# GpSimd's scatters and gathers of the second attention, paced by ScalarE's exponentials

**Profile.** How to read it: one execution, slowest core, us unless ns; L and a number is a source line. 1 busy time by engine, 2 the same in 40 slices (tenths; PEclk the granted TensorE clock), 3 DMA queues, 4 the chain that set the end, 5 groups by cost and what they waited for, 6 DMA issues and landing times. The chain is left out here.

```text
span 2129.1 us, 46951 instructions
## 1 busy us (share of the span) xinstructions
PE 1822.7 (86%) x15436; PEld 949.9 (45%) x15436; DVE 1386.4 (65%) x4246; ACT 1142.8 (54%) x2868; POOL 895.0 (42%) x1125
## 2 busy tenths in 40 slices
PE   7788878878658669999999999999999999499896
PEld 6456556555535413333333333333333333266554
DVE  4477877877721157777777677776778776233277
ACT  5555555555323217666666666666667666233221
POOL 0657888887620130244432444323443221300176
PEclk9789999999979859999999999999999999699999
DMA  3234322322568523434433244333343343144333
GB/s 101 89 124 154 115 94 88 113 97 80 178 193 238 158 85 106 115 85 120 128 103 117 76 121 126 104 119 83 117 123 110 111 118 80 38 166 161 112 109 99
DMA packets 147333, 247.66 MB, mean 116 GB/s; under 512 B 20868, under 2 KB 49556, under 8 KB 146596
## 3 DMA queue, kind: packets, MB, share of 16 engines
q1 hardware_dynamic: 138068, 220.80, 33.5%
q0 software_dynamic: 9072, 24.41, 4.1%
HBM read 198.16 MB, written 121.96 MB: 150 GB/s over the span
## 5 line engine op out<-in xcount | busy, mean ns | idle before, releaser
L1910 DVE CUSTOM_DVE_ANT_0 c_sums<-c_s,bias 128x512 f32<-128x512 f32 x1024 | 668.1, 686 | 253.5 <-PE c_s L1521 154.9
L1728 ACT ACTIVATE c_pT<-c_u 128x512 f32<-128x512 f32 x1024 | 556.4, 596 | 294.8 <-PE c_u L1539 245.6
L1539 PE MATMUL c_u<-spread_line,c_pick 128*32 128x512 bf16 x4096 | 318.8, 388 | 10.2 <-DMA spread_line<-tops_d 8.5
L1553 PE MATMUL c_o<-c_pT,c_vst 128*32 128x256 f32 x4096 | 314.2, 383 | 6.2 <-ACT c_pT L1728 5.0
L1521 PE MATMUL c_s<-c_kst,c_qst 64*128 64x512 bf16 x1024 | 230.4, 396 | 24.3 <-DVE c_tops L1910 19.0
L1529 PE MATMUL c_u<-c_qst,c_kst 64*128 64x512 bf16 x1024 | 211.8, 381 | 15.3 <-issue 7.9
L550 ACT ACTIVATE v<-a_bank,gain 128x64 f32<-128x64 f32 x768 | 166.0, 344 | 61.5 <-DVE vp L765 61.5
L1553 PEld LDWEIGHTS c_o<-c_pT,c_vst 128*32 128x32 f32 x4096 | 120.2, 110 | 123.4 <-issue 20.6
L403 PE MATMUL a_bank<-wv,xT 128*128 128x512 f32 x256 | 154.8, 692 | 19.0 <-ACT v L550 14.1
L613 POOL TENSOR_TENSOR q<-q,vp 128x1024 f32<-128x1024 f32 x48 | 125.0, 2603 | 84.6 <-DVE vp L765 83.1
L1539 PEld LDWEIGHTS c_u<-spread_line,c_pick 128*32 128x32 bf16 x4096 | 61.8, 94 | 202.9 <-issue 188.5
(11 more groups left out here) (271 smaller groups left out, 3006.2 us busy)
## 6 DMA issues: line engine op xcount, KB each, us to landing
xs_d<-in_zeros SPq DMA_DIRECT2D x16, 2048.0 KB, 10.4
zs_d<-in_zeros SPq DMA_DIRECT2D x16, 2048.0 KB, 11.0
spread_line<-tops_d SPq DMA_DIRECT2D x256, 64.0 KB
parts_d<-c_parts SPq DMA_DIRECT2D x32, 384.0 KB
c_kst<-parts_d SPq DMA_DIRECT2D x256, 48.0 KB
c_qst<-parts_d SPq DMA_DIRECT2D x256, 48.0 KB
d_w<-in_wd SPq DMA_DIRECT2D x24, 384.0 KB, 3.2
b_w<-in_wb SPq DMA_DIRECT2D x24, 321.0 KB, 4.4
```

The costliest lines, as they stand in the source:

```text
L1539: mm = nc.tensor.matmul(u_ps[bank_of(n)][ARRAY * k:ARRAY * (k + 1), :].rearrange("k (t q) -> k t q", t=T), pick[:, c, k, :], line[:, G * j ...
L1553: mm = nc.tensor.matmul(o_ps[ARRAY * i:ARRAY * (i + 1), half * 2 * P:(half + 1) * 2 * P], vst[s.par][:, c, f:f + ARRAY], pT[r % 2][:, i, h ...
L1728: nc.scalar.activation(pT[n // G % 2][:, n % G, :], u_ps[bank_of(n)][:], ACT.Exp).then_inc(sem("exp_done"), 1)
L1910: v.tensor_tensor_reduce(sums[n % 2][:], s_ps[bank_of(n)][:], bias, 1.0, -3.0e38, ALU.add, ALU.max, top_s[j % 2][:, k:k + 1]).then_inc(sem ...
```

**Old kernel.**

| what | before |
|---|---|
| time, median of 3 runs (range) | 2146.22 us (2143.88 to 2152.8) |
| the profiled execution: its own time / its span | 2131.15 us / 2129.1 us |
| PE busy over the span | 1822.7 us (86%) |
| DVE, ACT, POOL busy | 1386.4, 1142.8, 895.0 us |
| granted TensorE clock, mean | 0.933 |
| one body, from one sequence's scaling power on POOL to the next | 1218.56 to 1282.75, 64.19 us |
| in it: the four scatters' issue on POOL | 1243.95 to 1248.86 us |
| in it: the split on POOL | 1248.86 to 1256.56 us |
| in it: the four gathers' issue on POOL | 1257.83 to 1262.62 us |

**Task.**

```python
x = _layernorm(x + _L0_attn_ref(x, ...))
x = _layernorm(x + _L0_ffn_ref(x, ...))      # routed experts: each token's row goes to its expert
x = _layernorm(x + _L1_attn_ref(x, ...))     # the second attention
x = _layernorm(x + _L1_ffn_ref(x, ...))      # shared expert + routed experts

# second attention, 16 heads of 8
logits = jnp.einsum('bihd,bjhd->bhij', q, k) * scale + pos_bias[None]
attn = jax.nn.softmax(logits, axis=-1)
out = jnp.einsum('bhij,bjhd->bihd', attn, v).reshape(B, S, D)
return jnp.einsum('bsd,ed->bse', out, Wout)
```

**Modification.** A body of GpSimd's program ran: gathers for the sequence two ahead, their sum, the scaling powers, routing, scatters of the sequence before, split. The scatters of a sequence now stand one body later, at the head of it, so that they come behind the split; the first waits until ScalarE has finished 10 exponentials of the body (5 slots), each next one for one slot more. The gathers follow, the first at 8 slots, each next one two slots later. The sum of the gathered rows now stands behind the first scaling power. The last two sequences scatter without pacing.

```diff
+    SCATTER_AT = 5
+    GATHER_AT = 8
...
                     for t in range(T):
+                        if s.b > 1:
+                            pool.wait_ge(sem("exp_done"), ALL * (s.b - 2) + 2 * (GATHER_AT + 2 * t))
+                            apart(pool, sem("pool_passed"))
                         pool.indirect_dma_start(
                             out=yb[:, t, :], out_offset=None, in_=io["ys_d"],
...
                     for t in range(T):
+                        if s.b < NB - 2:
+                            pool.wait_ge(sem("exp_done"), ALL * (s.b + 2) + 2 * (SCATTER_AT + t))
+                            apart(pool, sem("pool_passed"))
                         pool.indirect_dma_start(
                             out=io["zs_d"], out_offset=bass.IndirectOffsetOnAxis(ap=slot[:, t:t + 1], axis=0),
...
                 def body(s, on):
 
+                    if s.b > 1:
+                        scatter(s.back(2))
                     if on.front:
                         gather(s.ahead().ahead())
-                        front_sum(s.ahead().ahead())
                     if on.tail:
                         tail_power(s.back())
                     if on.front:
+                        front_sum(s.ahead().ahead())
                         front_power(s.ahead().ahead())
                     if on.tail:
                         route_rows(s.back())
                         route_slots(s.back())
-                        scatter(s.back())
                     if on.front:
                         split(s.ahead().ahead(), pool, nc.gpsimd, ops)
...
                 bodies(body)
+                scatter(at(NB - 2))
                 tail_power(at(NB - 1))
```

**Predicted.** TensorE was taken to bound the second attention. From 2146 us, 8 for the bursts and 5 for costlier bursts were subtracted and 3 for the reload added, giving about 2136 us; range 2116 to 2152 us.

**Outcome.** New time over old: 0.9727, so faster.

The changed kernel takes 2087.88 us (median of four runs, 2086.73 to 2093.28) against 2146.66 us (2143.88 to 2152.8) for the kernel before on the same chip: a ratio of 0.9727, 95% interval 0.9703 to 0.9752, some 59 us less.

A forecast was written before the change was run, and what follows sets the result against it.

The forecast's parts named there:

- TensorE sets the pace: In the second attention, away from GpSimd's work, TensorE is busy 9.93 us of 10, so only its idle time can be won.
- A quarter on the bursts, 8 us: TensorE's idle time around the bursts, 33 us over 14 bodies if all alike; a quarter, 8 us, was to be won.
- Some 5 us with the lost clock, in one or two bodies: Some bursts cost more, with idle engines and lower clock, some 5 us; sparing one or two bodies gains 5 us more.
- The earlier split has slack: Scatters behind the split end it about 5 us earlier; its parts are needed a body later, so no gain counted.
- The gathered rows come in time: Last gather issued at slot 14, about 28 us into the body; sum wanted at slot 20, about 40 us: enough.
- Giving back 3 us at the reload of the maxima's line: Moved transfers meet this reload, for which TensorE waited 3.0 us in all; a cost of 3 us was counted.
- The feared loss of 1 us per body: Spaced transfers delay that reload and the stacks' loads in slots 8 to 16, 14 bodies, nothing won: 2160 us.

**Why the prediction was right in direction and missed the size.**

**The cause.** Four indirect transfers in a row on GpSimd (a burst), one every 1.3 to 1.4 us, made ScalarE, VectorE and TensorE start late. With them pulled apart and nothing else changed (a clear of an unused tile between them, old order, old slots) the kernel took 0.978 (0.9728 to 0.9832) of the time before, and the stretch of the second attention (from GpSimd's first scaling power to its last, 15 steps from one sequence to the next) 884.4 us against 946.5; the whole change gave 0.9727 (0.9703 to 0.9752) and 891.0 us. With the change's order and slots, but the transfers in bursts again, it took 1.0203, and the stretch 967.9 us. With the new order and no pacing at all it took 1.0094. So the gain is the distance between the transfers: 2.2 of the 2.7% come with it alone, and whether order and slots add the rest is not shown, as the two intervals meet. Why transfers in a row hold the other engines up stays open.

**TensorE sets the pace: right.** It was forecast to gain what it loses idle near the bursts. The stretch fell by 55.4 us while its work stayed the same: 35.6 us less idle time of TensorE and 19.9 us of shorter matmuls.

**"A quarter on the bursts, 8 us": wrong, and the step that failed.** The idle time beside the bursts was added up to 33 us over 14 bodies and three quarters of it were put down to the turn of a body, from one sequence to the next, with no row that said so. It was 35.6 us, and none of it needed the turn of a body: with spacing alone TensorE's idle time in the stretch fell from 55.8 to 15.7 us (884.42 - 868.75). A row to test this stood in the trace: ScalarE's waits summed over the stage, which show 23 waits for something remote, 64.8 us in all, longest 4.4 us. One of them was seen and taken for an incident of a few bodies.

**"Some 5 us with the lost clock, in one or two bodies": too small for the same reason.** The granted clock was at 0.95 to 0.97 in six of the 12 steps that hold both bursts and at 1.00 in all 12 after; it fell behind TensorE's idle time of some us, as before at 1190 to 1200 us (from 1192 to 1196 us TensorE was busy 1.25 of 4 us, and from 1195 to 1200 the clock stood at 0.50, 1.2 GHz). The shorter matmuls are worth 19.9 us in the stretch, not 5 us, and 15.5 of them lie in those six steps.

**The earlier split has slack: nothing speaks against it.** Scatters behind the split were to end the split some 5 us earlier, and that was to gain nothing. With the new order and no pacing the kernel took 1.0094 of the time before, though all eight transfers then stand in a row; with the old order, the late split and the transfers pulled apart it took 0.978.

**The gathered rows come in time: right.** The later gathers were not to delay the sum of their rows. In one body after, the sum ended at 1146.19 us and VectorE's first reading of it began at 1150.01.

**Giving back 3 us at the reload of the maxima's line: right in size, perhaps by luck.** The moved transfers were to meet the load that brings the row maxima back for TensorE. TensorE's wait for it rose from 3.0 to 6.0 us in the 900 us that were compared (860 to 1760 us). But in 888 to 1834 us, where before has 3.0 and after 6.0 us, the kernel with bursts in the change's slots has 2.8 us and the one with clears in the old slots 4.3; so that the new slots caused the rise is not shown. The feared loss of 1 us per body did not come.

The sum was 2136 us; with idle time at 35.6 and matmuls at 19.9 us less in place of 8 and 5 it would have been 2146 - 35.6 - 19.9 = about 2091 us, against 2087.88 measured. The 3 us at the reload are idle time of TensorE and already in the 35.6.

Two rivals stay weak. That VectorE and GpSimd fought for a common way into the on-chip memory: VectorE's maximum took 686 ns on average before and after, ScalarE and TensorE were late as well, and with the clears GpSimd worked 80 us more in the stretch while the stretch shrank. The Trainium skill, "SBUF — State Buffer", section "SBUF: two separate sides", says that only VectorE and GpSimd share a pair of ports, held by one of them for a whole instruction, and that the others wait for no one there; ScalarE's 4.42 us in the trace are then not a wait at that pair. That the DMA engines were full: in windows of 1 us before, they are, at the gathers (a busy share of 0.95 to 1.06 from 1191 to 1194 and from 1260 to 1262 us), but at the scatters from 1244 to 1250 us the share is 0.12 to 0.53, and ScalarE starts only after 2.90 us idle all the same. With the clears the share reaches 0.82 to 1.00 from 1229 to 1232 us, at gathers pulled apart, and TensorE is busy without a break from 1210 to 1240. So full DMA engines were neither needed nor enough. The Trainium skill, "Trainium Kernel Development and Optimization", section "Key Constraints", says that transfers issued from SyncE, ScalarE and GpSimd run on the same 16 DMA engines and interleave; no run here shows whether the engines' signals were held up on the way through them, at GpSimd's issue of the transfers, or elsewhere. That part stays open.

**What to carry to other kernels.**

Where several engines start late at the same moment, and the waits are for something that no engine did, look at what GpSimd issued just before: indirect transfers in a row can cost the other engines more than they cost GpSimd. Pull them apart, here to about two us from start to start; here some harmless work of GpSimd between them did it as well as waits on another engine's progress. Waits that are met already space nothing: in one body after, two gathers stood 1.35 us apart, and TensorE was idle 0.75 us behind them. Before a cost is sized from one body, sum the odd wait over the whole stage.

**What the runs showed of the hardware.**

- A burst of four indirect transfers of 128 rows of 512 bytes (an issue of 0.95 to 1.1 us each, one every 1.3 to 1.4 us) was followed by late starts on ScalarE (up to 4.4 us idle), VectorE (up to 3.8 us) and TensorE (up to 2.4 us), though by the profile the work that they waited for was done. At 2.1 to 2.3 us from start to start ScalarE had no such wait in the whole stretch, and the kernel took 0.978 of the time before, where the whole change took 0.9727.
- The effect depends on where the bursts stand, in a way that was not foreseen: with the two bursts in slots 5 and 11 of a body, behind the split, the kernel took 1.0203 (1.0149 to 1.0258) of the time that it took with them at the body's turn and ahead of the split.
- In this kernel pacing the gathers alone gave more than pacing the scatters alone: 0.9853 (0.9811 to 0.9895) of the time before against 0.9996 (0.9974 to 1.0018). Whether that is the kind of transfer or its place in a body is not shown.
- Where TensorE had been idle for some us behind a burst, its granted clock fell to the lower level for a while: at 0.50 from 1195 to 1200 us before, and at 0.95 to 0.97 over six of 12 whole steps; with the transfers spaced no such step was left.
